# Counting the out-degrees of a graph: VectorE sums over adjacency blocks in place of one TensorE product per edge tile

## What was changed

The counting product of each edge tile and the one-hot that it needs are gone. In their place VectorE sums each copied block (128 partitions, 10 source tiles, 48 columns in float32) along its columns, one instruction per block, 27 in all, and adds the 27 partial sums once at the end. The sum of block b stands in VectorE's stream ahead of the key of tile 6b+10 and waits for ScalarE's copy of that block. The semaphore `onehots_used` is now raised by the last adjacency product of a tile (of the very last tile no more). The addition of 1 to the degrees has moved behind the branch that tells ordinary from general inputs, and the load of `x_nodes` now waits for the summed degrees.

```diff
-        onehot_hi = at(X_AT + 10816, "onehot_hi", [P, ET, NT], BF16)
+        block_sums = at(X_AT + 10816, "block_sums", [P, NT, NB])
...
             with sp.Else():
-                sp.wait_ge(onehots_used, RT)
+                sp.wait_ge(deg_src_ready, 1)
                 sp.nop()
             sp.nop()
             sp.dma_start(x_nodes[:], x).then_inc(x_loaded, 16)
...
+            def block_sum(b):
+                lo, hi = max(0, BW * b - LEAD), min(NP, BW * (b + 1) - LEAD)
+                need(v, block_copied, b + 1)
+                nc.vector.tensor_reduce(block_sums[:, :, b], adj_src_dst[:, :, lo:hi].bitcast(F32),
+                                        axis=AX.X, op=ALU.add).then_inc(block_summed, 1)
+
             for t in range(RT + 18):
                 group = t // 4 + 1
+                if t >= 10 and (t - 10) % PER == 0 and (t - 10) // PER < NB:
+                    block_sum((t - 10) // PER)
...
                 if t < RT:
                     key_onehot(t)
-                if t == 1:
-                    wide = [P, ET, NT]
-                    nc.vector.tensor_tensor(onehot_hi[:], ten_neg[:].unsqueeze(1).to_broadcast(wide),
-                                            hi_neg[:].unsqueeze(2).to_broadcast(wide), ALU.is_equal).then_inc(hi_ready, 1)
...
-                if t == RT + 1:
-                    v.wait_ge(onehots_used, RT)
-                    nc.vector.tensor_scalar(deg_src[:], psum_bank[7][:, 0:NT], 1.0, None, ALU.add).then_inc(deg_src_plus1, 1)
                 for d in range(NT):
                     if t == PER * last_block(d) + 15:
                         transposed(d)
+                if t == PER * (NB - 1) + 11:
+                    v.wait_ge(block_summed, NB)
+                    nc.vector.tensor_reduce(deg_src[:], block_sums[:], axis=AX.X, op=ALU.add).then_inc(deg_src_ready, 1)
...
             with v.Else():
+                v.wait_ge(deg_src_ready, 1)
+                nc.vector.tensor_scalar(deg_src[:], deg_src[:], 1.0, None, ALU.add).then_inc(deg_src_plus1, 1)
                 v.nop()
...
-                if t == 0:
-                    pe.wait_ge(hi_ready, 1)
-                nc.tensor.matmul(psum_bank[7][:, 0:NT], onehot_lo[:, t % 16], onehot_hi[:, t], start=t == 0, stop=t == RT - 1).then_inc(onehots_used, 1)
+                if not final:
+                    last.then_inc(onehots_used, 1)
```

More of the change, by code:

```diff
@@ L368, in build @@
         lo_ready_dve = sem("lo_ready_dve")
-        hi_ready = sem("hi_ready")
+        block_summed = sem("block_summed")
+        deg_src_ready = sem("deg_src_ready")
         general_hi = sem("general_hi")
@@ L505, in _ @@
             with sp.If(general > PADDED):
-                sp.wait_ge(onehots_used, RT + NT * RT)
+                sp.wait_ge(deg_src_ready, 2)
                 sp.nop()
             with sp.Else():
-                sp.wait_ge(onehots_used, RT)
+                sp.wait_ge(deg_src_ready, 1)
                 sp.nop()
@@ L1216, in _ @@
             with v.If(general > PADDED):
+                v.wait_ge(block_done, NB)
                 with v.Fori(0, NT) as d:
                     with v.Fori(0, RT) as t:
-                        v.wait_ge(onehots_used, RT + d * RT + t)
+                        v.wait_ge(onehots_used, RT - 1 + d * RT + t)
                         nc.vector.tensor_scalar(onehot_lo[:, 0, :], iota_nodes[:, 0:P], lo_f32[:, bass.ds(t, 1)], None, ALU.is_equal)
@@ L1228, in _ @@
                     transposed(d, NT)
+                v.wait_ge(block_copied, NB + NT)
+                nc.vector.tensor_reduce(deg_src[:], adj_src_dst[:].bitcast(F32), axis=AX.X, op=ALU.add).then_inc(deg_src_ready, 1)
+                v.wait_ge(deg_src_ready, 2)
+                nc.vector.tensor_scalar(deg_src[:], deg_src[:], 1.0, None, ALU.add).then_inc(deg_src_plus1, 1)
                 v.nop()
             with v.Else():
+                v.wait_ge(deg_src_ready, 1)
+                nc.vector.tensor_scalar(deg_src[:], deg_src[:], 1.0, None, ALU.add).then_inc(deg_src_plus1, 1)
                 v.nop()
```

## The program it belongs to

```python
src = edge_index[0]
tar = edge_index[1]
feat = jnp.einsum('ni,oi->no', x, W) + b
deg = segment_sum(ones_e, src, num_segments=num_nodes) + 1.0
deg_inv_sqrt = jnp.where(deg > 0, deg ** (-0.5), 0.0)
w = deg_inv_sqrt[src] * deg_inv_sqrt[tar]
out = segment_sum(w[:, None] * feat[tar], src, num_segments=num_nodes)
out = out + feat * (1.0 / deg)[:, None]
...
```

## Where the time went without the edit

| what | us |
|---|---|
| time before, median of 3 runs (lowest to highest) | 1622.96 (1620.81 to 1626.69) |
| profiled execution, its own time and its span | 1620.66, 1618.9 |
| TensorE busy in the whole span | 1476.8 (91%) |
| VectorE busy in the whole span | 940.5 (58%) |
| in the 86 us from 20 to 106 us (edge tiles): TensorE, VectorE, ScalarE busy | 78.21, 59.55, 64.46 |
| the one VectorE instruction that makes `onehot_hi`, near the start | 1.818 |

### Its profile

How to read it: one execution, slowest core, us unless ns; L and a number is a source line. 1 busy time by engine, 2 the same in 40 slices (tenths; PEclk the granted TensorE clock), 3 DMA queues, 4 the chain that set the end, 5 groups by cost and what they waited for, 6 DMA issues and landing times.

```text
span 1618.9 us, 20409 instructions
## 1 busy us (share of the span) xinstructions
PE 1476.8 (91%) x6718; PEld 1160.0 (72%) x6718; DVE 940.5 (58%) x1561; ACT 505.2 (31%) x852; POOL 424.7 (26%) x570
## 2 busy tenths in 40 slices
PE   7989999999999999999999899588878887999995
PEld 4668877887887878878788787355555555878884
DVE  7666523243243252233546467688999984898555
ACT  7760321232131131122322211244444443332220
POOL 1001000100010101022002122677777772342111
PEclk9999799999999999999999999799999998999998
DMA  2010212122132121173231111566666653110111
GB/s 106 1 66 39 98 46 78 52 98 109 39 117 91 52 104 52 48 282 126 97 130 33 33 46 52 162 205 201 207 201 199 207 161 120 34 38 20 46 40 46
DMA packets 52367, 157.17 MB, mean 97 GB/s; under 512 B 7888, under 2 KB 8400, under 8 KB 49488
## 3 DMA queue, kind: packets, MB, share of 16 engines
q1 hardware_dynamic: 33104, 93.41, 16.8%
q0 software_dynamic: 19200, 62.93, 11.9%
HBM read 124.86 MB, written 31.46 MB: 97 GB/s over the span
## 4 chain that ended last, share of the span: by engine, by line
PE 73%; DVE 8%; issue 5%; DMA 5%; POOL 4%; ACT 2%; POOLq 0%; DVEq 0%; SPq 0%; ACTq 0%
PE banks L1853 14%; PE banks L1855 14%; PE banks L1854 14%; PE banks L1918 11%; PE banks L1805 3%; PE banks L1841 3%; PE banks L1951 3%; DMA gathered_more<-x_table,gather_index 2%; DVE messages L1532 2%; DMA gathered<-x_table,gather_index 2%; POOL gathered_more L751 2%; DVE edge_z L1549 1%; POOL gathered L751 1%; PE banks L1716 1%; PE banks L2042 1%
## 5 line engine op out<-in xcount | busy, mean ns | idle before, releaser
L1853 PE MATMUL banks<-w_first,x_agg_split 128*128 128x512 f32 x400 | 160.5, 401 | 4.5 <-DVE x_agg_split L1474 2.5
L1855 PE MATMUL banks<-w_first,x_agg_split 128*128 128x512 f32 x400 | 156.8, 392 | 0.0
L1854 PE MATMUL banks<-w_first,x_agg_split 128*128 128x512 f32 x400 | 156.6, 391 | 0.0
L698 POOL DMA_DIRECT2D g_spill<-g_out x40 | 21.9, 546 | 494.4 <-DVE r_out L1356 457.2
L1853 PE MATMUL banks<-w_hi,split 128*128 128x512 f32 x320 | 130.3, 407 | 11.0 <-DVE split L1590 5.9
L1853 PE MATMUL banks<-w_second,h_transposed 128*128 128x512 f32 x320 | 125.7, 393 | 7.0 <-DVE h_transposed L1345 7.0
L1855 PE MATMUL banks<-w_hi,split 128*128 128x512 f32 x320 | 126.1, 394 | 0.0
L1854 PE MATMUL banks<-w_lo,split 128*128 128x512 f32 x320 | 125.7, 393 | 0.0
L1855 PE MATMUL banks<-w_second,h_transposed 128*128 128x512 f32 x320 | 125.3, 392 | 0.0
L1854 PE MATMUL banks<-w_second,h_transposed 128*128 128x512 f32 x320 | 125.0, 391 | 0.0
L1045 ACT ACTIVATE messages<-edge_z 128x512 fp32r<-128x512 f32 x120 | 75.8, 632 | 137.6 <-PE banks L1974 59.3
(11 more groups left out here) (241 smaller groups left out, 3346.2 us busy)
## 6 DMA issues: line engine op xcount, KB each, us to landing
w_stage<-in_w_dram SPq DMA_DIRECT2D x8, 2048.0 KB, 8.1
g_spill<-g_out POOLq DMA_DIRECT2D x40, 256.0 KB, 2.3
r_spill<-r_out POOLq DMA_DIRECT2D x40, 256.0 KB, 2.6
g_raw<-g_spill SPq DMA_DIRECT2D x8, 1280.0 KB, 8.5
r_ring<-r_spill SPq DMA_DIRECT2D x40, 256.0 KB, 2.7
edge_attr_raw<-in_edge_attr_dram SPq DMA_DIRECT2D x40, 256.0 KB, 2.6
w_raw<-in_w_dram SPq DMA_DIRECT2D x32, 256.0 KB, 3.8
x_for_residual<-x_spill SPq DMA_DIRECT2D x20, 256.0 KB, 2.6
```

The source lines that it names most:

```text
L1853: nc.tensor.matmul(out, xh[:, c], wh[:, k, :], start=start and k == 0, stop=False)
L1854: nc.tensor.matmul(out, xh[:, c], wl[:, k, :], start=False, stop=False)
L1855: last = nc.tensor.matmul(out, xl[:, c], wh[:, k, :], start=False, stop=stop and k == KT - 1)
```

## Timing with the edit

New time over old: 1.0101, so slower.

| kernel | median us | lowest to highest |
|---|---|---|
| before, 6 runs | 1624.42 | 1620.81 to 1628.53 |
| after, 6 runs | 1640.77 | 1637.46 to 1645.06 |

The ratio is 1.0101 with a 95% interval of 1.008 to 1.0123: the change makes the kernel slower by about 16 us. The profiled execution took 1643.15 us, its span is 1641.4 us.

A forecast was written before the change was run, and what follows sets the result against it. In the first 110 us TensorE and VectorE feed each other tile by tile: 9 us lost to sums less 5 us freed makes the loop about 4 us longer, plus 2 us at the end, so plus 6: 1629 us, between 1620 and 1638.

The forecast's parts named there:

- The removal: Edge-tile loop: 157 counting products free about 5 us of TensorE's stream; the 1.8 us one-hot near the start goes too.
- The sum of a block stands ahead of the key and waits for the copy: VectorE's stream, block shown: 0.6 us sum and 0.3 us key after ScalarE's copy start the tile about 1 us later.
- 0.3 to 0.4 us per block on average, 9 us over 27: Edge-tile loop: average loss from sums, below 1 us through slack in other blocks and ScalarE catching up when TensorE stalls.
- The power at the end: Behind the loop: the 1.98 us power, hidden before the features' scaling, no longer hides behind the branch; adds 2 us.
- The rival, that the sums fall into VectorE's slack: Loop: keys run ahead, so it keeps the 5 us and most of the start's 1.8: 1619 us; faster had 0.13.

## Review

### Why the prediction had the direction right and the size wrong

**The main cause.** The kernel became slower by 16 us (1640.77 against 1624.42 us, ratio 1.0101) because the 27 block sums were put into the middle of VectorE's stream of keys, and TensorE cannot multiply an edge tile without its key. The forecast was 6 us, for 1629. Against a kernel that has no counting products and no sums, the loop over edge tiles ended 18.95 us later: 10.07 us with the waits for ScalarE's copies and sums of only 10 elements, 8.35 us with the full sums at a place where they hardly wait. The removal itself gave 4 to 5.8 us back, and 1.72 us came on behind the loop.

| term | forecast us | measured us |
|---|---|---|
| counting products and their one-hot removed | -5 | -5.8 (loop's end 97.93 with no sums, 103.72 before); about -4 without the clock's share before |
| sums in VectorE's stream: wait and work | +9 | +18.95 (116.88 with, 97.93 without) |
| power no longer hidden behind the loop | +2 | +1.72 |
| sum | +6 | +14.88, of 16.35 by the medians |

**"The sum of a block stands ahead of the key and waits for the copy": right.** The forecast said that in a block like the one shown the product would start about 1 us later. After the change the product starts 0.99 us behind the copy's end, against 0.02 us in the block of before that the forecast had read, and a sum took 0.65 us where 0.6 was estimated. The Trainium skill, "PSUM — Partial Sum Buffer", section "Engine vs sequencer instructions", says that the queues of ScalarE, VectorE and GpSimd are strictly first in, first out. The trace agrees: VectorE stands idle 15.1 us in front of sums whose input is not there, the keys behind them are late, and TensorE's wait for keys grows from 13.4 to 29.8 us.

**"0.3 to 0.4 us per block on average, 9 us over 27": the step that failed.** It was 0.70 us (18.95 / 27). Two things went wrong in it. First, the 16 us of sums were taken to fit into VectorE's idle time, because VectorE was busy only 59.55 of 86 us before. So the work was priced only where a sum follows a late copy, as 0.6 of the 1 us in that one block, and at nothing elsewhere. With the sums one block later, where ScalarE's copy was waited for only 1.1 us, the loop still ended 8.35 us behind the one with no sums: about half of the work (16.9 us) showed. VectorE's idle time was not free. In the 86 us from 20 to 106 us before, 25.5 of its 26.45 idle us were waits for other engines' results, most of them in two rows:

```profile
DVE adj_dst_src L1179 <- PE banks L1747: 12.5, 7, 4.1
DVE x_split L1162 <- ACT x_split L850: 8.5, 6, 2.5
```

With the late sums VectorE was busy 18.14 and 18.68 of 20 us in the stretches from 40 to 60 and from 80 to 100 us. Secondly, ScalarE was expected to catch up when TensorE stalls. It did so only in part: with the waits in place and sums of only 10 elements, VectorE was held 15 times, for 17.2 us in all, and the loop ended 10.07 us behind the one with no sums. Of these, 4.2 us had been lost when the fifth block was copied (30.87 us against 26.68). The first copy stands behind the weights (1.88 us) and the low one-hots of two groups in ScalarE's own stream; after the change the first sum alone held VectorE for 4.05 us. The forecast reasoned from a block in the middle of the loop and left the start out.

**The removal: about right.** The forecast took 0.03 us per tile from the distance of two starts, 5 us in all. Without counting products and without sums the loop ended 5.8 us earlier. About 1.7 us of that come from the clock, which in the profiled execution of before fell to its lower level (1.2 GHz) for some 3 us near 72 us and did not without the sums; that leaves about 4 us. By the medians that kernel was 5.2 us faster (ratio 0.9966, 0.9948 to 0.9984), although the exposed power was in it, so the term is known to a few us only.

**The power at the end: right.** The forecast added 2 us, because the power no longer hides once the addition of 1 stands behind the branch. It took 1.99 us there, and ScalarE waited 2.36 us for it; 1.72 us of that are a loss.

**The rival, that the sums fall into VectorE's slack, fell.** Even one block later, with hardly a wait, they cost more than the removal gives: 1628.3 us, 1.005 of before (1.0032 to 1.0067).

**What stays open.** The traces account for 14.88 of some 16 us by the start of the first aggregation. If the about 1.7 us that the clock cost the loop before are rare among its executions, the account is some 16.6 us and nothing is missing; but only one execution of before has a trace, so this is not shown. Behind that point single profiled executions differ from each other by several us: the kernel with no sums was 4.1 us ahead of before at the first aggregation (106.4 against 110.5) and 1.4 us ahead at the edge layer (1025.9 against 1027.3), and from there to the end of the span it took 592.0 us, before 591.6, after 598.8. With the sums one block later the first aggregation starts 4.28 us later than before (114.75 against 110.47) and the edge layer 6.1 us later (1033.4 against 1027.3), inside the 5.2 to 10.9 us of its ratio; the 1.8 us in between have no cause shown.

### What to carry to other kernels

Idle time of an engine in a table of busy times is not free room: ask what stands behind the new instruction in the same queue and who waits for it, and price the work and its wait separately. An instruction that waits for a third engine belongs far enough behind that engine's work, one whole block here, for the wait never to end last, and the start of a loop, where that engine is late for other reasons, is to be looked at by itself. If the work is then still dearer than what it replaces, as here (8.35 us against 5.8 at most), the place was not the only fault. And before two profiled executions are subtracted, compare their granted clock stretch by stretch: here it was worth about 1.7 us in one and about 3 us in another, as much as some of the terms.

### What the hardware showed that was not expected

With the additions moved to GpSimd, which stood idle, VectorE's keys took 429 ns in the mean instead of 337 and up to 1353 ns, and the loop ended at 110.68 us instead of 97.93 with no sums, about 3 us of it by a lower granted clock. ScalarE's instructions kept their length (one-hots 722 ns, copies 547 against 549). The Trainium skill, "GPSIMD Engine Reference", section "1. Specifications", says that GpSimd shares its SBUF interfaces with VectorE and contends with VectorE's instructions in a 2-port performance mode or with two SBUF inputs. The trace agrees in part. VectorE's keys are longer, by 13.7 us in all (58.4 against 44.7), and so is the subtraction with two inputs that splits the rows, 995 ns in the mean against 685; GpSimd's own additions range from 1.20 to 2.48 us. But VectorE's low one-hots, which have two inputs as well, kept their length (682 ns against 684), and no run shows in which mode the keys work.
